# Five places for halves and rests, six slots for loads, in a four-layer graph kernel

**Profiler page.** How to read it: one execution, slowest core, us unless ns; L and a number is a source line. 1 busy time by engine, 2 the same in 40 slices (tenths; PEclk the granted TensorE clock), 3 DMA queues, 4 the chain that set the end, 5 groups by cost and what they waited for, 6 DMA issues and landing times.

```text
span 883.0 us, 10939 instructions
## 1 busy us (share of the span) xinstructions
PE 811.4 (92%) x3604; PEld 648.6 (73%) x3604; DVE 768.5 (87%) x1336; ACT 661.9 (75%) x1075; POOL 181.7 (21%) x176
## 2 busy tenths in 40 slices
PE   0099999999888899999999999989999999999998
PEld 0077788888676677678678788767788887888886
DVE  5678999999988897698898887899899899999996
ACT  3586966767898766788787877977677778787773
POOL 2212213440331302200321112145323012000000
PEclk9999999999999999999999999999999999999999
DMA  9999999888566765899889886989768989999981
GB/s 355 410 410 422 380 402 412 328 329 330 194 241 241 280 238 199 333 352 371 335 322 336 326 324 245 348 328 371 286 238 298 378 297 362 373 384 382 393 311 60
DMA packets 41097, 285.34 MB, mean 323 GB/s; under 512 B 4560, under 2 KB 4688, under 8 KB 6864
## 3 DMA queue, kind: packets, MB, share of 16 engines
q1 hardware_dynamic: 39888, 282.54, 83.4%
q10 hardware_dynamic: 1152, 2.10, 0.6%
HBM read 282.53 MB, written 2.10 MB: 322 GB/s over the span
## 4 chain that ended last, share of the span: by engine, by line
PE 52%; DVE 19%; DMA 10%; ACT 8%; issue 5%; POOL 4%; SPq 1%; ACTq 0%; DVEq 0%; POOLq 0%
PE acc L1134 16%; PE acc L1137 15%; PE acc L1136 15%; DVE lo L790 10%; DMA raw<-adj_rows 5%; DMA raw<-adj_tiles 3%; ACT hi L638 3%; PE acc L1128 2%; DMA x<-x_rows 2%; ACT h L661 2%; POOL raw L1250 2%; DVE stats L809 1%; PE m_ps L1110 1%; POOL ln_scale L1229 1%; DVE relu_o L829 1%
## 5 line engine op out<-in xcount | busy, mean ns | idle before, releaser
L790 DVE TENSOR_TENSOR lo<-raw,hi 128x1024 fp32r<-128x1024 f32 x456 | 547.8, 1237 | 55.9 <-ACT hi L638 44.9
L638 ACT CAST hi<-raw 128x1024 fp32r<-128x1024 f32 x456 | 469.8, 1050 | 139.5 <-PE acc L1137 121.4
L1134 PE MATMUL acc<-hi,s_hi 128*128 128x512 f32 x980 | 392.1, 400 | 18.7 <-DVE lo L790 8.3
L1137 PE MATMUL acc<-hi,s_lo 128*128 128x512 f32 x980 | 383.6, 391 | 0.0
L1136 PE MATMUL acc<-lo,s_hi 128*128 128x512 f32 x980 | 383.4, 391 | 0.0
L1134 PEld LDWEIGHTS acc<-hi,s_hi 128*128 128x128 f32 x980 | 184.8, 189 | 68.5 <-DVE lo L790 17.5
L1137 PEld LDWEIGHTS acc<-hi,s_lo 128*128 128x128 f32 x980 | 184.7, 188 | 39.5
L1136 PEld LDWEIGHTS acc<-lo,s_hi 128*128 128x128 f32 x980 | 184.8, 189 | 38.5 <-issue 1.9
L1229 POOL TENSOR_TENSOR ln_scale<-var_eps,minus_half 128x4 f32<-128x4 f32 x24 | 38.7, 1614 | 232.4 <-DVE minus_mean L819 232.4
L1250 POOL TENSOR_TENSOR raw<-raw,ident 128x128 f32<-128x128 f32 x64 | 61.4, 990 | 116.6 <-DVE o_sb L803 53.8
L661 ACT ACTIVATE h<-x,ln_bias,ln_scale 128x128 f32<-128x128 f32 x128 | 52.7, 484 | 39.1 <-POOL ln_bias L1231 38.6
(11 more groups left out here) (138 smaller groups left out, 542.0 us busy)
## 6 DMA issues: line engine op xcount, KB each, us to landing
raw<-adj_tiles SPq DMA_DIRECT2D x239, 1024.0 KB, 6.3
raw<-adj_rows SPq DMA_DIRECT2D x28, 1024.0 KB, 11.4
x<-x_rows SPq DMA_DIRECT2D x8, 256.0 KB, 9.7
out_rows<-x ACTq DMA_DIRECT2D x8, 256.0 KB, 2.6
w<-weights SPq DMA_DIRECT2D x1, 256.0 KB, 3.1
bias<-biases SPq DMA_DIRECT2D x1, 192.0 KB, 3.3
```

Of the source, the lines that this page charges most:

```text
L638: nc.scalar.copy(hi[:, NO[u] % SPLIT, :], raw[:, SLOT[n], hh * UNIT:(hh + 1) * UNIT]).then_inc(hi_ready, 1)
L790: nc.vector.tensor_tensor(lo[:, NO[u] % SPLIT, :], src, hi[:, NO[u] % SPLIT, :].bitcast(FP32), ALU.subtract).then_inc(lo_ready, 1)
L1134: nc.tensor.matmul(acc[bank][:], s_hi[layer % 2][:, j, :], a, start=run not in started, stop=False)
L1137: last = nc.tensor.matmul(acc[bank][:], s_lo[layer % 2][:, j, :], a, start=False, stop=ends)
```

**Old kernel.**

| | before |
|---|---|
| median of 3 runs | 885.36 us (883.37 to 887.92) |
| the profiled execution's own time | 884.72 us |
| its span | 883.0 us |
| TensorE busy | 811.4 us (92%) |
| VectorE busy | 768.5 us (87%) |
| ScalarE busy | 661.9 us (75%) |
| GpSimd busy | 181.7 us (21%) |
| transfers | 285.34 MB, 323 GB/s over the span |

**Task.**

```python
h = relu(layernorm(x)); x = x + relu(norm_adj(adj + I) @ (h @ W0) + b0)      # row sums of adj needed
h = relu(layernorm(x)); x = x + hyperbolic(adj @ logmap(h @ W1.T, b1))
h = relu(layernorm(x)); x = x + (norm_adj(adj + I) @ h) @ W2.T + b2
h = relu(layernorm(x)); x = x + relu(adj @ (h @ W3))
```

**Change tried.** The rings `hi` and `lo` get five places in place of four (each place holds 4 KB per partition in each ring), and `raw` six slots in place of seven (8 KB per partition each), so that the memory used is the same. The order of the tiles and of the loads is the same; `plan` is run with the new numbers, so that the slot of each load and the order of steps on each engine may come out otherwise.

```diff
--- before.py
+++ after.py
@@ -17,8 +17,8 @@
 TILE = TILES * SLAB
 UNIT = TILE // 2
 LAST = SLABS - 1
-SLOTS = 7
-SPLIT = 4
+SLOTS = 6
+SPLIT = 5
 BANKS = 4
 STAGED = 6
 SEGMENTS = 3
```

**Forecast.** The prediction took TensorE to bound the kernel once it runs; 885.4 us, less 2.5 for the fifth place, plus 4 for the missing slot, made 887 us, 8 in 10 between 877 and 898 us.

**Effect.** The kernel now needs 3.2% more time.

The changed kernel takes 913.43 us (911.17 to 914.85, 4 runs) beside 884.87 us (883.37 to 887.92, 4 runs) for the kernel before: ratio 1.032, 95% interval 1.0294 to 1.0347. That is 28.6 us slower.

What follows compares the result with a forecast made beforehand.

Steps and rivals of the forecast that it cites:

- The missing slot: Loads at the start: three instead of four slots carry row pieces in the first 40 us, late refills move TensorE's start; 4 us charged.
- even three under way: Load queues: three loads under way instead of about four, landing after about 7.5 us, above the shortest 5.6 us; queues mostly fed.
- The way to slower that the prediction named: Load queues, busy through 100 to 160 us: gaps at each held tile, four or five loads' time in all, giving 897 us.
- The fifth place: Rings: ScalarE and VectorE get one half further ahead, taking back 2 to 3 us of TensorE's 8.3 us waiting for rests.
- the 10.3 us that TensorE idles between 220 and 280 us: Stretch crowded with small work: named among those holding most of the 8.3 us TensorE waits for rests, where a place pays.
- nothing late, where ScalarE waits for TensorE: After the start: no charge for the missing slot, 0 us, where ScalarE waits for TensorE.

**Why the prediction was wrong.**

I had forecast 887 us, from 877 to 898; it became 913.4 us, 28.6 us more than before.

**The main cause: with five places the kernel's own scheduler puts halves of tiles ahead of the steps that feed TensorE's next sources.** (A half of a tile, split into a rounded part and a rest, is one operand of TensorE's products and stands in a place of the ring; the rounded sources, made by steps of ScalarE, VectorE and GpSimd, are the other.) The failed step is this: the prediction took the change for two buffer sizes with the order of work as it was, and its sum has no term for the orders. Yet the diff's two constants are also inputs of the scheduler that writes each engine's list. With six slots and five places but the lists of the kernel before, the kernel takes 894.5 us; with the new lists 913.4 us. 18.9 us of the 28.6 us are the lists. New lists are not bad as such: six slots and four places with lists made for them take 895.7 us. With a seventh slot in the first sweep for both, the exchange of the old lists for the new costs 27.9 us (880.7 to 908.6 us). With the new lists only up to the steps planned before 250 us, the kernel takes 895.5 us, so with six slots it is the later part of the lists that does it. There the rounding of the sources that half 150 needs moves from after half 151 to after half 154, when all five places hold halves that TensorE can't use, and the steps before it stand behind more halves too. The loss arises between the 132nd and the 192nd of the 456 rests, 19 us there, of which a few come back later: in that stretch TensorE waits 12.6 us for sources in the changed kernel, against 0.8 us with the old lists there, and is busy 7.5 us longer, part of that at the lower clock. Over the whole span its waits for sources went from 9.9 to 29.7 us. Which of the moved steps carries how much of the 18 us was not taken apart. The scheduler's own planned end, worked out from its rough durations, moves by 26.7 us (874.6 to 901.3 us), and with the old lists at the new sizes it is 884.2 us.

**The missing slot: the right place, the wrong size.** The prediction charged 4 us at the start of the first sweep and nothing later, as loads queued up and even three under way would keep the queues fed. With the slot alone taken away (old lists, four places) the kernel takes 908.4 us, 23.9 us more than before. In the first 40 us the reasoning held (busy 2.68 for 2.89 us of TensorE, 365 for 384 GB/s, and the landing median fell to 7.6 us where about 7.5 was expected). But it was read from the first 60 us, where the landing median before is 10.2 us because loads queue. At 150 to 190 us tiles loaded ahead hold slots, each free slot is refilled only when a rest is done, and the next step needs that very load: 4.7 to 7.9 us each turn, with the DMA at a share of 0.53 from 180 to 200 us (old lists, five places). With the slot alone missing, the kernel is 5.0 us late at the 48th of the 456 rests and 16.1 us at the 72nd. Seven loads in a seventh slot during the first sweep alone bring 13.9 us (894.5 to 880.7 us) with the old lists. The way to slower that the prediction named, gaps in the queues at held tiles worth 10 us, was this mechanism, but placed at 100 to 160 us and without the lists.

**The fifth place: right direction, too small.** The prediction gave it 2.5 us out of the 8.3 us that TensorE's tile products wait for rests. With the old lists and the early seventh slot, the kernel is 3.8 us faster than before, 880.7 us, and waits for rests 5.0 us. With six slots throughout the same 3.3 us of waits go (8.3 to 5.0 us), but the place is worth 13.8 us (908.4 to 894.5 us). The gain comes bit by bit, 4.4 us by the 84th rest, 9.9 us by the 192nd and 13.2 us by the 444th; what carries it beyond the waits for rests stays open. The prediction also pointed at the 10.3 us that TensorE idles between 220 and 280 us: 3.5 us of them are waits for rests, 5.6 us waits for ScalarE's copies `hT`, and over the whole span these go only from 7.6 to 6.9 us with the fifth place and the old lists.

**The late sweeps: "nothing late, where ScalarE waits for TensorE" did not hold.** With the slot alone missing, the kernel is 16.1 us late from the 72nd to the 240th rest and 22.6 us from the 350th on, so 6.6 us come late. ScalarE did wait for TensorE there; the missing slot showed on another engine. GpSimd waits 15.48 in place of 12.63 us for a tile of the diagonal to land, to which it adds the identity, and only then takes up the layer norm of the sources that TensorE next waits 4.37 us for.

**The clock: not in the sum.** In the trace, after TensorE's idle stretches of 7.5 and 6.2 us the granted clock is 0.74 from 160 to 180 us and 0.83 from 400 to 420 us, means over its two levels of 1.2 and 2.4 GHz; before, it was 1.00 in 160 to 180 us. The same 3604 matmuls took 818.4 us in place of 811.4: 7.0 us come on top of the idle time. The Trainium skill's page "TensorE: Matmul & The Clock Gate", section "Part 1: The HAM clock gate", says that the array falls to 1.2 GHz when it has been idle; this case's trace agrees (0.74).

So the steps that were measured one after another lead from the kernel before to the changed one: 884.5, plus 10.1 for six slots and five places with the old lists (13.9 for the early slot, less 3.8), plus 0.9 for the new lists up to 250 us, plus 18.0 for those behind, is 913.5 us. The split depends on the order of the steps: the slot costs 23.9 us with four places and the old lists, and the lists 18.9 us at six slots but 27.9 us with the early seventh slot, since late sources and late loads in part hide each other.

**What to carry to other kernels.**

Where a buffer count is also an input of a scheduler, or of anything else that orders instructions, a change of it is two changes; compare the order of every engine first, above all how many ring entries are written ahead of the step that feeds them, and time the new sizes with the old order. Where the scheduler gives a planned end, look at it before the run: here it moved by 26.7 us, and the kernel's time by 28.6 us. A ring place is worth its memory only if what is put in it can be used: on an engine that runs in order, running ahead on one input delays the other. Read a slot's worth from the stretch where loads are issued just in time (a landing followed at once by the step that waited for it), not from one where they queue; memory that lies idle in that stretch can serve as the missing slot. Look also at what the engines off the critical path wait for: a late load reached TensorE through GpSimd's list.

**What was unexpected in the hardware.**

How long a 1 MB load takes to land goes by how many are ahead of it: the median of the first 60 us went from 10.2 to 7.6 us with one slot less at nearly the same rate (384 and 365 GB/s over 40 us), and with the DMA half idle a 1 MB load still needed 4.73 and 4.76 us, beside 2.7 us by the rate of 384 GB/s. Where a load is issued only when the next step already needs it, all of this time is laid bare. The Trainium skill's page "DMA: Bandwidth & Descriptors", section "Rules for kernel authors", advises to issue a transfer early and to wait for it late, so that the fixed cost is overlapped; the 13.9 us that seven loads issued earlier bring agree with it.
